# Adapter matmuls padded to the whole array, the second norm's variance summed in spread form, and fewer weight tiles decoded ahead in an adaLN transformer block

**Profile.** How to read it: one execution, slowest core, us unless ns; L and a number is a source line. 1 busy time by engine, 2 the same in 40 slices (tenths; PEclk the granted TensorE clock), 3 DMA queues, 4 the chain that set the end, 5 groups by cost and what they waited for, 6 DMA issues and landing times.

```text
span 819.0 us, 8243 instructions; the slowest of 8 cores (795.5 to 819.0 us)
## 1 busy us (share of the span) xinstructions
PE 754.0 (92%) x2980; PEld 540.7 (66%) x2980; DVE 508.8 (62%) x794; ACT 496.5 (61%) x448; POOL 33.7 (4%) x81
## 2 busy tenths in 40 slices
PE   1899999899566999999999998889999999999998
PEld 1476877688445565556555476667777777777765
DVE  5474858787237699999999966244464745551302
ACT  1016645456301877887788976689999998683100
POOL 0112000000100000000000010000000000000000
PEclk9988887788857999999999999589999999999999
DMA  8996996985692696788563558335446346432001
GB/s 257 290 292 207 297 287 202 268 286 152 164 268 72 158 245 172 204 220 231 192 193 125 183 176 253 115 118 164 164 152 237 109 143 212 162 97 80 0 1 51
DMA packets 59465, 147.42 MB, mean 180 GB/s; under 512 B 6712, under 2 KB 30328, under 8 KB 56456
## 3 DMA queue, kind: packets, MB, share of 16 engines
q1 hardware_dynamic: 51712, 119.04, 48.4%
q0 software_dynamic: 7712, 27.86, 11.5%
HBM read 123.54 MB, written 23.33 MB: 179 GB/s over the span
## 4 chain that ended last, share of the span: by engine, by line
PE 69%; DVE 6%; DMA 6%; ACT 3%; SPq 1%; issue 1%; DVEq 0%; ACTq 0%
PE ps L1342 19%; PE ps L1259 14%; PE ps L1359 10%; PE ps L1209 4%; PE ps L1128 3%; PE ps L1348 3%; PE ps L1236 3%; DMA xt_sb<-xt_d 2%; PE ps L1239 2%; PE ps L1151 2%; PE ps L1203 2%; ACT decs_sb L641 2%; DMA qs_sb<-qh_scratch 2%; DMA cods_sb<-dcodes_d 2%; PE ps L1355 1%; PE ps L1164 1%
## 5 line engine op out<-in xcount | busy, mean ns | idle before, releaser
L641 ACT ACTIVATE decs_sb<-decs_sb,cuts_sb 128x3072 f32<-128x3072 f32 (+2 forms) x170 | 326.3, 1926 | 2.8
L1342 PE MATMUL ps<-h_sb,gu_ring_sb 128*128 128x256 f32 (+1 forms) x704 | 164.4, 387 | 0.0
L1342 PEld LDWEIGHTS ps<-h_sb,gu_ring_sb 128*128 128x128 f32 (+1 forms) x704 | 131.8, 190 | 28.2 <-issue 8.4
L729 ACT ACTIVATE pt_sb<-ps 128x512 f32<-128x512 f32 x136 | 80.1, 600 | 38.4 <-PE ps L1236 26.8
L641 ACT ACTIVATE decs_sb<-cods_sb,cuts_sb 128x3072 f32<-128x3072 int32 (+3 forms) x34 | 65.1, 1921 | 46.0 <-DMA cods_sb<-dcodes_d 42.8
L1359 PE MATMUL ps<-x_sb,d_ring_sb 128*128 128x256 f32 (+1 forms) x352 | 81.9, 385 | 0.0
L1259 PE MATMUL ps<-pt_sb,v_all_sb 128*65 128x512 f32 (+1 forms) x160 | 81.5, 593 | 0.2 <-ACT o_sb_sb L718 0.2
L1128 PE MATMUL ps<-xt_sb,wkc_sb 128*128 128x256 f32 x256 | 72.7, 451 | 7.2 <-DMA xt_sb<-xt_d 4.3
L1359 PEld LDWEIGHTS ps<-x_sb,d_ring_sb 128*128 128x128 f32 (+1 forms) x352 | 65.0, 190 | 17.3 <-issue 9.3
L778 DVE SCALAR_TENSOR_TENSOR decs_sb<-cods_sb,decs_sb 128x1024 f32<-128x1024 f32 (+3 forms) x36 | 74.7, 2079 | 2.1 <-DVE cods_sb L775 0.5
L1084 DVE SCALAR_TENSOR_TENSOR x_sb<-relu_sb,ps 128x256 f32<-128x256 f32 (+1 forms) x22 | 9.1, 419 | 102.4 <-ACT relu_sb L756 102.4
(11 more groups left out here) (154 smaller groups left out, 845.1 us busy)
## 6 DMA issues: line engine op xcount, KB each, us to landing
wm_sb<-wmod_d POOLq DMA_DIRECT2D x40, 512.0 KB, 12.8
stash<-decs_sb SPq DMA_DIRECT2D x27, 512.0 KB, 7.1
cods_sb<-gcodes_d SPq DMA_DIRECT2D x21, 512.0 KB, 7.9
cods_sb<-ucodes_d SPq DMA_DIRECT2D x21, 512.0 KB, 6.8
cods_sb<-dcodes_d SPq DMA_DIRECT2D x21, 512.0 KB, 9.2
gu_ring_sb<-stash SPq DMA_DIRECT2D x18, 512.0 KB, 7.6
xt_sb<-xt_d SPq DMA_DIRECT2D x8, 1024.0 KB, 18.0
xtok_sb<-x_d SPq DMA_DIRECT2D x8, 1024.0 KB, 10.9
```

The source lines that it names most:

```text
L641: ins = act.activation(decs[0:rows, b:b + count, 0:cols], source[0:rows, b:b + count, 0:cols], ACT.Prelu, scale=scale, bias=cuts[0:rows, i ...
L729: act.activation(pt[at % PT_RING][:], st_ps[at % ST_BANKS], ACT.Exp, scale=SCALE).then_inc(p_ready, 1)
L1342: last = pe.matmul(out, w[:, k * n:(k + 1) * n], h2[:, k, :], start=(k == 0), stop=False)
```

**Old kernel.**

| | before |
|---|---|
| time, median of 3 | 819.27 us (818.73 to 819.62) |
| time of the profiled execution | 820.83 us |
| its span on the slowest core (core 4) | 819.0 us |
| spans of the 8 cores | 795.5 to 819.0 us |
| TensorE (PE) busy | 754.0 us, 92% |
| VectorE (DVE) busy | 508.8 us, 62% |
| ScalarE (ACT) busy | 496.5 us, 61% |
| DMA | 147.42 MB, mean 180 GB/s |

**Computes.**

```python
def _layernorm(x, axis=-1, eps=1e-05):
    m = jnp.mean(x, axis=axis, keepdims=True)
    v = jnp.var(x, axis=axis, keepdims=True)
    return (x - m) / jnp.sqrt(v + eps)

    # attention: D = 1024, 32 query heads, 8 key/value heads, head size 32, causal, rotary
    q, k, v = x @ Wq, x @ Wk, x @ Wv
    ...
    attn = jax.nn.softmax(scores, axis=-1)
    ctx = jnp.einsum('bhqk,bhkd->bhqd', attn, v_h)
    return ctx @ Wo

    # feed-forward: DM = 1024, DFF = 2752, R = 16, BLOCK = 64, 4-bit codes held as int32
    def dequant4(codes, absmax):
        o, i = codes.shape
        w = NF4[codes].reshape(o, i // BLOCK, BLOCK) * absmax[:, :, None]
        return w.reshape(o, i)
    y1 = x1 @ Wg + x1 @ g_lora_a @ g_lora_b
    y2 = x1 @ Wu + x1 @ u_lora_a @ u_lora_b
    x3 = jax.nn.relu(y1) * y2
    y3 = x3 @ Wd + x3 @ d_lora_a @ d_lora_b

    x = L0_attn_x                      # 1 x 2048 x 1024, float32
    mod = (_silu(L0_c) @ L0_wmod).reshape(L0_c.shape[0], 6, 1, -1)
    sa, ca, ga, sb, cb, gb = (mod[:, 0], mod[:, 1], mod[:, 2], mod[:, 3], mod[:, 4], mod[:, 5])
    ga = (2 * (ga >= 0) - 1) * jnp.maximum(jnp.abs(ga), 0.25)
    gb = (2 * (gb >= 0) - 1) * jnp.maximum(jnp.abs(gb), 0.25)
    h = _layernorm(x, axis=-1) * (1 + ca) + sa
    x = x + ga * _L0_attn_ref(h, L0_attn_Wq, L0_attn_Wk, L0_attn_Wv, L0_attn_Wo)
    h = _layernorm(x, axis=-1) * (1 + cb) + sb
    x = x + gb * _L0_ffn_ref(h, ...)
    return x
```

**Change tried.**

- Adapters: `lora_b`, `z` and `dlora_b` get 128 rows, of which all but the adapters' are zero, and the products with `lora_a` and `dlora_a` are taken 96 columns wide; GpSimd writes the zeros. In step 0 the gate matmuls alternate with those of the adapters' first product, and the up matmuls follow them.
- Second norm: the variance is summed by 8 matmuls with `inv_d` as weights and the squares as 256 moving columns, so that each partition holds it for every token; root, reciprocal and the correction work on 128x256, and the multiplication back to rows with two transposing matmuls is gone.
- Decoding: seven tiles are stashed instead of nine, one is decoded between attention and norm instead of two, and the other fourteen (the last one half as wide) in the steps. In the projections ScalarE decodes two tiles instead of four (half a tile beside each of the blocks 1, 2, 5 and 6). Of the first tile of the steps one pass stands ahead of the norm (three before), and none between the norm and the copy of the first adapter product (three before). The order of the steps begins with the tile made ahead and two stashed ones, and `lines_of_step` deals the passes anew; by it steps 0 to 15 get 76 passes over whole tiles, step 16 one, and steps 16 to 19 the small ones of the last tile.

```diff
@@ -105,21 +105,24 @@
 G, U, DN = range(3)
-STASHED = 9
-DIRECT = NF - STASHED
+STASHED = 7
+KEPT_AHEAD = 2
+DIRECT = NF - STASHED - 1
 UNITS = 3 * NF
 STASH_UNITS = 3 * STASHED
-UNITS_IN_BLOCK = (0, 0, 3, 0, 3, 0, 3, 0)
+UNITS_IN_BLOCK = (0, 0, 0, 0, 3, 0, 0, 0)
+LINES_OF_BLOCK = {1: (0, 0), 2: (0, 1), 5: (1, 0), 6: (1, 1)}
 UNITS_IN_GROUP = (2,) * NKV
-PASSES_BEFORE_X1 = 3
+PASSES_BEFORE_X1 = 1
 SCALED_TOGETHER = 4
-    order, kept, made = [], list(range(STASHED)), list(range(STASHED, NF))
-    for i in range(NF):
-        order.append(made.pop(0) if (i * DIRECT) % NF < DIRECT else kept.pop(0))
+    order, kept, made = [STASHED, *range(KEPT_AHEAD)], list(range(KEPT_AHEAD, STASHED)), list(range(STASHED + 1, NF))
+    left = NF - len(order)
+    for i in range(left):
+        order.append(made.pop(0) if (i * DIRECT) % left < DIRECT else kept.pop(0))
     return order
@@ -190,6 +193,7 @@
 LORA_ROWS = 2 * R
+FULL = 3 * P // 4
@@ -264,9 +268,9 @@
         stats, mv, work, sign = sb("stats", [P, 2, 2, 6]), sb("mv", [P, 2, 2]), sb("work", [P, 4, 2]), sb("sign", [P, KD])
-        cuts = sb("cuts", [P, LINES])
-        lora_a = sb("lora_a", [P, KD, LORA_ROWS])
-        dlora_a = sb("dlora_a", [P, NF, R])
+        cuts, eps = sb("cuts", [P, LINES]), sb("eps", [P, 1])
+        lora_a = sb("lora_a", [P, KD * LORA_ROWS + FULL - LORA_ROWS])
+        dlora_a = sb("dlora_a", [P, NF * R + FULL - R])
@@ -318,11 +322,10 @@
             relu = [sb(f"relu{b}", [P, OWN], on=st) for b in range(2)]
-            z = sb("z", [LORA_ROWS, OWN], on=st)
-            dz = z[0:R, :]
-            lora_b = [sb(f"lora_b{b}", [LORA_ROWS, 2, P], on=st) for b in range(RING)]
-
-            dlora_b = sb("dlora_b", [R, D], on=st)
+            z = sb("z", [P, OWN], on=st)
+            lora_b = [sb(f"lora_b{b}", [P, 2, P], on=st) for b in range(RING)]
+
+            dlora_b = sb("dlora_b", [P, D], on=st)
             used = 2 * RING * D + 2 * KD * OWN + 6 * OWN + RING * 2 * P + D
@@ -339,9 +342,9 @@
         y_ps = [ps[:, 4 + j // 2, j % 2 * OWN:(j % 2 + 1) * OWN] for j in range(KD)]
-        mean_ps, var_ps, r2_ps = ps[:, 4, 0:OWN], ps[:, 5, 0:2], ps[:, 6, 0:OWN]
+        mean_ps, var_ps = ps[:, 4, 0:OWN], ps[:, 5, 0:OWN]
         gu_ps = [ps[:, b, :] for b in range(3)]
-        z_ps, dz_ps = ps[0:LORA_ROWS, 3, 0:OWN], ps[0:R, 3, 0:OWN]
+        z_ps = ps[:, 3, 0:OWN]
@@ -386,11 +389,19 @@
         step_of = {f: i for i, f in enumerate(FEED)}
-        in_lines = [(3 * f + u, 1 if f == NF - 1 else 3, i) for f in range(STASHED + 2, NF) for i in range(LINES) for u in range(3 if f == NF - 1 else 1)]
-        lines_of_step = [-(-i * len(in_lines) // (NF - 3)) for i in range(NF - 2)] + [len(in_lines)] * 3
-        tiles_of_step = [[f for f in range(STASHED + 2, NF) if lines_of_step[i] <= max(at for at, (n, _, _) in enumerate(in_lines) if n // 3 == f) < lines_of_step[i + 1]]
-                         for i in range(NF)]
-        units_after_step = (3 * (STASHED + 2) + 3 * np.cumsum([len(t) for t in tiles_of_step])).tolist()
+        in_lines = [(3 * f + u, 1 if f == NF - 1 else 3, i) for f in range(STASHED + 1, NF) for i in range(LINES) for u in range(3 if f == NF - 1 else 1)]
+        in_lines = in_lines[PASSES_BEFORE_X1:]
+        decoded_at, lines_of_step = {STASHED - 1: -1, STASHED: -1}, [0]
+        for i in range(NF):
+            at, share = lines_of_step[-1], -(-(i + 1) * len(in_lines) // (NF - 2))
+            while at < min(share, len(in_lines)) and decoded_at[in_lines[at][0] // 3 - 2] < i:
+                at += 1
+                f = in_lines[at - 1][0] // 3
+                if at == len(in_lines) or in_lines[at][0] // 3 != f:
+                    decoded_at[f] = max(i, step_of[f] - RING)
+            lines_of_step.append(at)
+        tiles_of_step = [[f for f in range(STASHED + 1, NF) if decoded_at[f] == i] for i in range(NF)]
+        units_after_step = (3 * (STASHED + 1) + 3 * np.cumsum([len(t) for t in tiles_of_step])).tolist()
         assert units_of_block[-1] % 3 == 0 and units_of_group[-1] + 2 == STASH_UNITS and units_after_step[-1] == UNITS
@@ -534,7 +545,7 @@
                         sp.wait_ge(up_done, i - RING + 1)
-                    sp.dma_start(lora_b[i % RING][:, :, 0:width(f)], lora_b_d[:, :, f * P:f * P + width(f)]).then_inc(lora_b_in[i % RING], DMA)
+                    sp.dma_start(lora_b[i % RING][0:LORA_ROWS, :, 0:width(f)], lora_b_d[:, :, f * P:f * P + width(f)]).then_inc(lora_b_in[i % RING], DMA)
                     if not is_stashed(f):
@@ -554,10 +565,11 @@
                 sp.wait_ge(o_done, KD // 2)
-                sp.dma_start(dlora_b[:], dlora_b_d).then_inc(dlora_in, DMA)
+                sp.wait_ge(zeroed, 2)
+                sp.dma_start(dlora_b[0:R, :], dlora_b_d).then_inc(dlora_in, DMA)
                 for i in range(RING - 1):
                     load_step(i)
-                for n in range(sent, 3 * (STASHED + 2) + UNIT_BUFS):
+                for n in range(sent, 3 * (STASHED + 1) + UNIT_BUFS):
                     load_unit(n)
@@ -604,9 +616,12 @@
                 load_mods(range(2 * KD, 2 * KD + MOD_RING))
-                pool.dma_start(lora_a[:], lora_a_d).then_inc(lora_in, DMA)
-                pool.dma_start(dlora_a[:, 0:NF - 1, :], dlora_a_d).then_inc(lora_in, DMA)
-                pool.dma_start(dlora_a[0:TAIL, NF - 1, :], dlora_at_d).then_inc(lora_in, DMA)
+                pool.memset(lora_a[:, KD * LORA_ROWS:], 0.0)
+                pool.memset(dlora_a[:, (NF - 1) * R:], 0.0).then_inc(zeroed, 1)
+                pool.dma_start(lora_a[:, 0:KD * LORA_ROWS], lora_a_d.rearrange("p k r -> p (k r)")).then_inc(lora_in, DMA)
+                pool.dma_start(dlora_a[:, 0:(NF - 1) * R], dlora_a_d.rearrange("p f r -> p (f r)")).then_inc(lora_in, DMA)
+                pool.wait_ge(zeroed, 1)
+                pool.dma_start(dlora_a[0:TAIL, (NF - 1) * R:NF * R], dlora_at_d).then_inc(lora_in, DMA)
                 for k in range(WQ_RING, KD):
@@ -617,6 +632,11 @@
                     pool.dma_start(wo[:, k - WO_RING, :], wo_d[:, k, :]).then_inc(late_wo_in[k - WO_RING], DMA)
+                pool.wait_ge(o_done, KD // 2)
+                for b in range(RING):
+                    pool.memset(lora_b[b][:], 0.0)
+                pool.memset(z[:], 0.0)
+                pool.memset(dlora_b[:], 0.0).then_inc(zeroed, 1)
                 load_mods(range(MODS_BEFORE_X1, len(MOD_TILES)))
@@ -693,12 +713,13 @@
                 root(1)
-                tile_lines(0, range(LINES // 2))
                 for b in range(1, NBLK):
                         root(b + 1)
-                    tile_lines(b // 2, range(b % 2 * LINES // 2, (b % 2 + 1) * LINES // 2))
+                    if b in LINES_OF_BLOCK:
+                        f, part = LINES_OF_BLOCK[b]
+                        tile_lines(f, range(part * LINES // 2, (part + 1) * LINES // 2))
                     copy_v(b)
@@ -733,19 +754,20 @@
                 copy_o(NKV - 1)
+                act.activation(work[:, 3, :], vmask[:, 0, 0:2], ACT.Sqrt)
                 tile_lines(STASHED, range(LINES))
                 tile_lines(STASHED + 1, range(PASSES_BEFORE_X1))
-                act.activation(work[:, 3, :], vmask[:, 0, 0:2], ACT.Sqrt)
                 for j in range(KD):
                     act.activation(squares[:, j, :], h2[:, j, :], ACT.Square).then_inc(squared, 1)
-                root(NBLK)
+                act.wait_ge(var_done, 1)
+                act.activation(relu[0][:], var_ps, ACT.Sqrt, bias=eps[:]).then_inc(root2_done, 1)
                 for j in range(KD):
                     act.activation(h2[:, j, :], h2[:, j, :], ACT.Identity, scale=mod_c[:, CB, j:j + 1], bias=mod_c[:, SB, j:j + 1]).then_inc(h2_ready, 1)
-                tile_lines(STASHED + 1, range(PASSES_BEFORE_X1, LINES))
                 act.wait_ge(z_done, 1)
-                act.activation(z[:], z_ps, ACT.Copy, scale=1 / SIGNED).then_inc(z_copied, 1)
+                act.wait_ge(zeroed, 2)
+                act.activation(z[0:LORA_ROWS, :], z_ps[0:LORA_ROWS, :], ACT.Copy, scale=1 / SIGNED).then_inc(z_copied, 1)
                 for i, f in enumerate(FEED):
@@ -757,7 +779,7 @@
                 act.wait_ge(z_done, 2)
-                act.activation(dz, dz_ps, ACT.Copy, scale=1 / SIGNED).then_inc(z_copied, 1)
+                act.activation(z[0:R, :], z_ps[0:R, :], ACT.Copy, scale=1 / SIGNED).then_inc(z_copied, 1)
@@ -1068,14 +1091,16 @@
                 dve.wait_ge(var_done, 1)
-                dve.tensor_scalar(work[:, 0, :], var_ps, EPS, None, ALU.add).then_inc(var_ready, 1)
-                dve.wait_ge(sqrt_done, NBLK + 1)
-                inverse_root(dve, chain, work, r_c[:, NBLK, :]).then_inc(r2_ready, 1)
-                dve.wait_ge(r2_done, 1)
+                root2, r2, near = relu[0][:], x3[0][:], x3[1][:]
+                dve.wait_ge(root2_done, 1)
+                chain.link(dve.reciprocal(r2, root2))
+                chain.link(dve.tensor_tensor(near, r2, r2, ALU.mult))
```

(53 more changed lines are left out.)

**Predicted.** The prediction took ScalarE's decode passes to replace TensorE as the limit in the feed-forward steps. It summed 819 - 6 (end) - 6 (projections) = 807 us, range 797 to 818.

**Outcome.** Run time went down by 2.5%.

| | before | after |
|---|---|---|
| time, median of 4 | 819.44 us (818.73 to 821.03) | 798.77 us |
| ratio of the times, 95% interval | | 0.9754 (0.9728 to 0.978) |
| span of the slowest core | 819.0 us (core 4) | 796.2 us (core 6) |
| spans of the 8 cores | 795.5 to 819.0 us | 778.6 to 796.2 us |
| TensorE busy | 754.0 us | 732.7 us |

A forecast was written before the change was run, and what follows sets the result against it.

The forecast's parts named there:

- A step of TensorE falls from 12.53 to 11.65 us.: Feed-forward steps: with every matmul on the whole array, 27 at 0.431 us make 11.65 us, 0.88 us less per step.
- the 19 of the forecast: Feed-forward steps: 0.88 us less per step gives 19 us over the 22 steps, if TensorE stayed the limit.
- ScalarE takes over and holds the steps to step 15.: Feed-forward steps: 74 decode passes, 16 ReLUs and stalls put step 15's ReLU 222 us on, near 747.5; ScalarE 14 us a step.
- The norm makes the copy ten us earlier.: Second norm: the copy of the adapters' first product comes near 525.3 instead of 535.47 us, ten us earlier.
- the terms that the forecast lists: Second norm: shorter variance, earlier squares, three decode passes gone, against 3.45 us of gate matmuls and about 3 of wider arithmetic.
- Two tiles less in the projections give 6 us.: Projections: two tiles fewer decoded, stored and read back, where the chain holds waits for tokens and keys; counted as 6 us.
- Codes come late, 1.5 us for each tile, and the kernel gets slower.: ScalarE's 13 new tiles: buffers freed only after VectorE's decode; with no projections gain, 832 us; slower had chance 0.10.
- the 5 us that the forecast had set for all stalls: Feed-forward steps: some 5 us of ScalarE stalls counted within the 222 us before the ReLU of step 15.
- 33 us earlier if TensorE stayed the limit: Kernel end: TensorE alone would end some 33 us earlier, from shorter steps and the earlier copy.
- 6 at the end once ScalarE held the steps: Kernel end: behind step 15's ReLU remain 58.5 us of gate/up and down groups, so 806 instead of 812.

**Why the time came out below the forecast, though inside its range.**

The change took the kernel from 819.4 to 798.8 us. Main cause: TensorE's feed-forward steps lost the cost of the adapters' narrow matmuls. Without any of the new decoding, the kernel with the padding and the new norm took 793.9 us (ratio to before 0.9712), no more than the full change, and with the new norm but without the padding 809.1 us (ratio 0.9928). So behind the old decoding padding is worth about 2.2%, and in the steps it is seen as 16.3 us; the norm with the alternating first step is worth about 0.7%, with an interval from 0.2 to 1.2%. The new decoding takes 20 us out of the front (the part up to the scores) and 4 out of the norm, puts 23 into the steps, and brings nothing on top.

The order in which the parts are counted matters, as two of them overlap. In the changed kernel with the padding alone undone the time was 804.7 us, 0.983 of the 819.0 us of the kernel before beside it, and with the new decoding undone as well the ratio was 0.9928. So on narrow matmuls the new decoding was likely still a gain (single executions of the two overlap), and the padding on top of it was worth only 5.9 us. What the wider matmuls free on TensorE and what the new decoding puts on ScalarE meet in the same steps.

Point by point:

- "A step of TensorE falls from 12.53 to 11.65 us." Right. After the change eight full matmuls take 3.45 us behind an adapter's, and an adapter's matmul 0.43 instead of 0.62 or 0.54. Nearly the full worth is seen where ScalarE hardly holds the steps: with the old decoding they fell from 271.9 to 255.6 us when the padding was put in, 16.3 us against the 19 of the forecast; on the slowest core 3.9 us came back as a wait for `x3`. The 0.20 us behind a narrow matmul agree in direction with the Trainium skill, TensorEngine Tiling, section Key Properties, by which changing the tiling mode drains TensorE; no run here changes the mode without also changing the rows or columns.
- "ScalarE takes over and holds the steps to step 15." Right, and to the size. The forecast had 222 us from the copy of the adapters' first product to the ReLU of step 15; it was 221.4 (507.84 to 729.22), with the 74 passes and 16 ReLUs that it had counted. It had 281 us from the copy to the first matmul with `dlora_b`; it was 281.2 on the slowest core. With half of the columns in ScalarE's passes these 281.2 us fell to 253.7, and the kernel took 769.8 us. For the same reason the padding was worth only 5.9 us in the changed kernel.
- "The norm makes the copy ten us earlier." Right in size on the slowest core, in part by luck. From the first sum of the residual to the copy that core took 32.5 us before, and 22.9 after; the terms that the forecast lists add up to 9. But on the mean of the cores it was 29.6 before and 23.0 after, 6.6 us. The stretch was the longest where the codes for ScalarE's last tile ahead of the norm came latest: 7.7 us late on that core, and on the two cores where they came 3 us late it took 26.6 us. With the new norm on the old decoding, where they came 2.2 to 4.2 us late, it took 27.2 to 27.7. So the new form of the norm did not shorten this stretch, though its variance takes 3.72 us instead of 6.99: its wider arithmetic and the gate matmuls between took that back, and those gate matmuls are then missing from the steps (271.9 us instead of 274.4). The other 4.3 us, from 27.3 to 23.0, came with the new decoding, which leaves one of ScalarE's passes of 2.85 us ahead of the norm instead of three, and none before the copy instead of three.
- "Two tiles less in the projections give 6 us." This step failed: the term was too small by a factor of three. The output projection's first sum came at 484.9 instead of 503.0 us on the slowest cores, 18 us earlier, and the scores began 22 us earlier on the mean of the cores. The forecast had counted waits for transfers. What held the front was the arithmetic of the decoding. In the chain VectorE decodes a tile between the blocks, ahead of the next keys and of the statistics on which the next loads wait. With two tiles' arithmetic cut to 64 columns, on ScalarE and VectorE together, and all transfers left, the scores of the kernel before began 15.4 us earlier, at 211.3 us, where the changed kernel's cores of the same granted clock, 0.81, had them (211.3 and 212.9). With 5.9 MB of transfers cut, and all arithmetic left, they began 7.1 us earlier.
- The sum: 819.0 - 18.1 (front) - 9.6 (norm) + 4.8 (steps) = 796.1 us, and the span was 796.2. The forecast of 807 was 8 us above the measured 798.8 and 11 above this span; the term of the projections alone makes 12. It nearly used up the 10 us that the range left below 807: that 798.8 lies inside, by 2 us, is owed to the width of the range.
- "Codes come late, 1.5 us for each tile, and the kernel gets slower." It did not happen: ScalarE waited 5.5 us for codes over 12 whole tiles, near the 5 us that the forecast had set for all stalls.

What the forecast didn't ask is whether the decoding part belongs in the change. It had both numbers: 33 us earlier if TensorE stayed the limit, and 6 at the end once ScalarE held the steps. The 27 us between them are by its own sum what the three whole tiles more in the steps cost; the runs with and without them differ by 23 us in the steps.

What stays open: what the decoding part alone does to the kernel before, which was not tried; whether the decoding part costs 5 us, as the medians say, or nothing (the intervals overlap, and the mean span of the eight cores is the same, 785.3 with it and 785.4 without); whether ScalarE's or VectorE's decoding held the front; and what taking that work away gives on a core with the full clock, as the run that did it had 0.81 on every core.

**What to carry to other kernels.**

Work moved out of a front into a loop is free only as long as the engine that does it has room there: here ScalarE was busy 94.28 of 100 us from 600 to 700 us already, and three more tiles made it the limit, by about as much (23 us) as front and norm had gained (24). Narrow matmuls between wide ones cost twice, in themselves (0.62 against 0.43 us) and in the group behind them (3.65 against 3.45), and zeros in the unused rows and columns take both away; it pays only where TensorE is what the loop waits for (16.3 us of the steps here, 5.9 us behind the busier ScalarE). Ask of background work not only what it transfers but what stands behind it in its engine's order.

**What the runs showed of the hardware.**

The granted clock in the projections has two courses, and in the changed kernel they set which core is the slowest. Core 4 and core 6 of the changed kernel, 90 to 120 and 120 to 150 us (us, PE busy, PEld, DVE, ACT, POOL, granted clock, DMA share, GB/s):

```profile
90.00:120.00 30.00, 30.00 (x143) 26.46 (x142) 17.89 (x49) 11.91 (x13) 1.09 (x2) 1.00 1.01 310
120.00:150.00 30.00, 29.71 (x142) 25.95 (x141) 28.54 (x55) 2.80 (x8) 1.05 (x2) 1.00 0.93 272
```

```profile
90.00:120.00 30.00, 30.00 (x118) 25.49 (x117) 23.11 (x60) 10.83 (x10) 1.10 (x2) 0.81 0.96 299
120.00:150.00 30.00, 30.00 (x118) 25.52 (x117) 17.95 (x40) 3.48 (x9) 1.05 (x2) 0.81 0.58 158
```

Both are busy with hardly a gap, yet one gets the full clock and does 143 matmul instructions in 30 us, the other 0.81 and 118. Cores 6 and 7 stayed at 0.81 and began the scores at 212.9 and 211.3 us, the others at 198.6 to 205.2. With the decode arithmetic of two tiles cut to 64 columns in the kernel before, all eight cores had 0.81. In stretches of 4 us from 60 to 100 us core 6 shows 0.81 in each, so this is no mean of the levels 1.2 and 2.4 GHz but lies between them. The Trainium skill, TensorE: Matmul & The Clock Gate, section Seeing it yourself, has such a third state: a limiter that takes a whole die to 13/16 of the clock once three of its cores run dense matmuls. The level agrees, as 13/16 is 0.81. That the whole die goes there does not: in the same execution cores 4 and 5 of that die had 0.95 from 60 to 200 us, and cores 6 and 7 had 0.81.

What goes together is a pair of cores. In each of the eight profiled executions, cores 0 and 1, 2 and 3, 4 and 5, and 6 and 7 had the same course from 60 to 200 us: both of a pair 0.78 to 0.81, or both 0.90 to 0.96. In the kernel before the low pairs were 2 and 3, and 4 and 5, one on each die. No run here shows what decides between the two courses.
